# Recurrent weights prepared inside attention, and router logits in four column tiles

## The edit

The weights of the recurrence are loaded at the start of attention into memory that later holds `XU`/`XT`, and VectorE makes their parts in attention's first batch, at given groups. TensorE does the two small steps of the search for the largest element there too. The condition's weights are loaded in the feed-forward. In the recurrent block VectorE splits the first input ahead of its other setup, and TensorE does the input products before the condition's. The router's inputs are loaded in the recurrent block; its logits come from 8 products with 32 weight columns (8 used) as the stationary side, one column tile for each 512 tokens, and are copied and turned back.

```diff
+class Recurrent: ...   # holds U, Wx, scales, largest, Cv, cond at fixed addresses

 def attend(...):
             def _(sp):
+                for dst, src, done in ((Uf, rec.u_h, u_in), (Wf, rec.w_x, w_in)):
+                    sp.dma_start(dst, src.rearrange("(k p) n -> p k n", p=P)).then_inc(done, 16)
...
                 def between(g):
+                    if g == 3:
+                        pe.wait_ge(largest_ready, 1)
+                        pe.transpose(bank(7, 0, P)[0:1, :], rec.largest[:, 2:3], ident[:]).then_inc(largest_mm, 1)
+                    if g == 5:
+                        pe.wait_ge(largest_ready, 2)
+                        pe.matmul(bank(7, P, P + 1), ones, row, start=True, stop=True).then_inc(largest_mm, 1)
+                    if g == 8:
+                        pe.wait_ge(largest_ready, 3)
...
+                def find_largest():
+                    dve.wait_ge(u_in, 16)
+                    dve.tensor_reduce(rec.largest[:, 0:1], Uf..., AX.X, ALU.max)
+                def find_smallest():
+                    link(dve.tensor_reduce(rec.largest[:, 1:2], Uf..., AX.X, ALU.min))
+                    link(dve.tensor_scalar(rec.largest[:, 1:2], rec.largest[:, 1:2], -1.0, None, ALU.mult))
+                    dve.memset(ones, 1.0)
+                    dve.tensor_tensor(rec.largest[:, 2:3], ..., ALU.max).then_inc(largest_ready, 1)
+                def bound_largest():    # waits for largest_mm 1; two small operations
+                def find_factors():     # waits for largest_mm 2; a copy and eight small operations
+                def part_u(n):          # n = 0: U high (128x1536); n = 1: U low
+                def part_w(n):          # n = 0..3: W high, rest, middle, low (128x1536 each)
...
                     if g and n % 4 == 0:
                         copy_o(g // 4 - 1)
+                    if g == 1:
+                        find_largest()
+                    if g == 2:
+                        find_smallest()
+                    if g == 3:
+                        bound_largest()
+                    if g == 5:
+                        find_factors()
+                    if g in (6, 7):
+                        part_u(g - 6)
+                    if 12 <= g < 16:
+                        part_w(g - 12)

 def feed_forward(...):
+                sp.dma_start(rec.Cv[:], rec.c_v.rearrange("(k p) n -> p k n", p=P)).then_inc(rec.loaded, 16)
+                sp.dma_start(rec.cond[:], rec.cond_t.rearrange("(k p) b -> p k b", p=P)).then_inc(rec.loaded, 16)

 def gru(...):
-                # loads of Uf, Cv, cond, bias, Wf
+                sp.dma_start(bias[:], b_v...).then_inc(bias_in, 16)
+                router.load(sp)         # WR, cond, bias of the router
...
-                PIECES = [(condition, (g, m)) for g in (1, 0, 2) for m in range(2)]
-                PIECES += [(project, (g, m, k, wp, xp)) ...]
+                PIECES = [(project, (g, m, k, wp, xp)) ...]
+                X_PIECES = len(PIECES)
+                PIECES += [(condition, (g, m)) for g in (1, 0, 2) for m in range(2)]
...
                 pe.wait_ge(x_split, 4)
-                for piece, where in PIECES:
+                for n, (piece, where) in enumerate(PIECES):
+                    if n == X_PIECES:
+                        pe.wait_ge(v_ready, 4)
                     piece(0, *where)
...
-                # ScalarE and VectorE: search for the largest, scale factors, parts of U and W, then the sum V, then split_x
+                for n in range(4):
+                    split_x(0, n)
+                # the memsets as before
+                dve.wait_ge(bias_in, 16)
+                dve.tensor_scalar(bias[:], bias[:], SUMS, None, ALU.mult).then_inc(prep, 1)
+                # the sum V in three parts as before, SUMS folded into its first operation
+                for n in range(4):
+                    split_x(1, n)

 def shared_and_routed(...):
-                # loads of WR, cond, bias
...
-                for t in range(T):
-                    for k in range(2):
-                        mm = pe.matmul(PS[:, 0, t * NE:t * NE + NE], XT[:, k, t * P:t * P + P], WR[:, k, :],
+                for k in range(2):
+                    for n in range(BLOCKS):
+                        mm = pe.matmul(PS[n * COLS:n * COLS + COLS, 0, :], WC[:, k, :], XT[:, k, n * N:n * N + N],
                                        start=(k == 0), stop=(k == 1), skip_group_check=True)
                 mm.then_inc(logit_mm, 1)
+                pe.wait_ge(logits_copied, 1)
+                for t in range(TB):
+                    mm = pe.transpose(PS[:, 7, t * P:t * P + P], LT[:, t * P:t * P + P], ident[:])
+                mm.then_inc(logits_turned, 1)
...
-                # rank, zero and pick rows made before the logits are in
+                link(dve.memset(WC[:], 0.0))
+                dve.wait_ge(r_in, 48)
+                dve.tensor_copy(WC[:, :, 0:NE], WR[:, 0:2, :])
+                # cond_rep, split_x(0)
+                dve.wait_ge(logit_mm, 1)
+                dve.tensor_copy(LT[:], PS[:, 0, :]).then_inc(logits_copied, 1)
+                # rank, zero, pick rows, then CL
+                dve.wait_ge(logits_turned, 1)
+                for n in range(BLOCKS):
+                    ins = dve.tensor_tensor(SEL[:, n * TB:n * TB + TB, :], turned[:, n, :, 0:NE],
+                                            CL[:].unsqueeze(1).broadcast_to([P, TB, NE]), ALU.add)
```

More of the change, by code:

```diff
@@ L616, in _, with __init__, attend @@
                         head_factors(columns, dve, SSH[:], T3, HR[:], HT[:], HF[:, 0:NT, :], lambda: None)
-def attend(nc, w_o, b_o, w_f1, w_f2, ada, X, QKV, HF, C, XU, ident, residual, ff_in, counts):
+class Recurrent:
+    SUMS, SMALL, LARGE = 2.0 ** 6, 2.0 ** 3, 2.0 ** 14
+    EXPONENT = 0x7F800000
+    TOP = 229344
+    def __init__(self, nc, w_x, u_h, c_v, cond_t, loaded):
+        self.w_x, self.u_h, self.c_v, self.cond_t, self.loaded = w_x, u_h, c_v, cond_t, loaded
+        at = self.TOP - 6144
+        self.U = nc.alloc_sbuf_tensor_at("u_parts", [P, 2, 2, 3 * D], F16, offset=at)
+        at -= 9216
+        self.Wx = nc.alloc_sbuf_tensor_at("w_x_parts", [P, 3, 2, 3 * D], BF16, offset=at)
+        self.scales = nc.alloc_sbuf_tensor_at("scales", [P, 4], F32, offset=at - 32)
+        self.largest = nc.alloc_sbuf_tensor_at("largest", [P, 3], F32, offset=at - 64)
+        self.Cv = nc.alloc_sbuf_tensor_at("c_v_sb", [P, 2, 3 * D], F32, offset=at - 64 - 6144)
+        self.cond = nc.alloc_sbuf_tensor_at("cond_v", [P, 2, B], F32, offset=at - 96 - 6144)
+def attend(nc, w_o, b_o, w_f1, w_f2, ada, X, QKV, HF, C, XU, XT, ident, residual, ff_in, counts, rec):
     G = B * 16
@@ L650, in attend @@
         T3 = sb("qkv_cols_rest", [P, 4, 3 * (B - 1) * NT])
-        HRR, HTR, LTR = (sb(name, [P, (B - 1) * NT, 3 * H]) for name in ("head_rsqrt_rest", "head_tmp_rest", "log_tmp_rest"))
+        HRR, HTR = (sb(name, [P, (B - 1) * NT, 3 * H]) for name in ("head_rsqrt_rest", "head_tmp_rest"))
+        flat_xt, raw = XT[:].rearrange("p k n -> p (k n)"), 2 * 3 * D
+        Uf, Wf = (flat_xt[:, n * raw:(n + 1) * raw].rearrange("p (k n) -> p k n", k=2) for n in range(2))
+        LTR = flat_xt[:, 2 * raw:2 * raw + (B - 1) * NT * 3 * H].rearrange("p (n h) -> p n h", h=3 * H)
+        ones, row = flat_xt[0:1, 2 * raw + 768:2 * raw + 768 + P], flat_xt[0:1, 2 * raw + 896:2 * raw + 897]
         PS = ctx.enter_context(nc.psum_tensor("ps_attn", [P, 8, 512], F32))
@@ L937, in copy_q @@
                     dve.tensor_copy(QT[:, i % 2, :, j * P:j * P + P], bank(7, 0, D).rearrange("p (c t) -> p c t", c=2)).then_inc(q_copied, 1)
+                U, Wx = rec.U, rec.Wx
+                power, factor_u, factor_h, undo = (rec.scales[:, n:n + 1] for n in range(4))
+                def find_largest():
+                    dve.wait_ge(u_in, 16)
+                    dve.tensor_reduce(rec.largest[:, 0:1], Uf.rearrange("p k n -> p (k n)"), AX.X, ALU.max)
+                def find_smallest():
+                    link(dve.tensor_reduce(rec.largest[:, 1:2], Uf.rearrange("p k n -> p (k n)"), AX.X, ALU.min))
+                    link(dve.tensor_scalar(rec.largest[:, 1:2], rec.largest[:, 1:2], -1.0, None, ALU.mult))
+                    dve.memset(ones, 1.0)
+                    dve.tensor_tensor(rec.largest[:, 2:3], rec.largest[:, 0:1], rec.largest[:, 1:2], ALU.max).then_inc(largest_ready, 1)
@@ new lines, in bound_largest @@
+                def bound_largest():
+                    dve.wait_ge(largest_mm, 1)
+                    link(dve.tensor_reduce(row, bank(7, 0, P)[0:1, :], AX.X, ALU.max))
+                    dve.tensor_scalar(row, row, 2.0 ** -6, 2.0 ** 23, ALU.max, ALU.min).then_inc(largest_ready, 1)
+                def find_factors():
+                    dve.wait_ge(largest_mm, 2)
+                    dve.tensor_copy(power, bank(7, P, P + 1)).then_inc(largest_ready, 1)
+                    dve.wait_ge(largest_ready, 3)
```

(135 more changed lines are left out.)

76 lines of the change are left out of this document (13 added, 63 removed).

## The program it belongs to

```python
x = x + L0(x, cond)   # hyperbolic attention block: 16 heads, feed-forward of 1024
x = x + L1(cond, x)   # GRU over the 512 tokens
x = x + L2(x, cond)   # 2 shared and 8 routed experts, top 2
x = x + L3(x, cond)   # 4 gated experts and a shared one

# L1, per step
z = sigmoid(x_t @ W_z + h @ U_z + cond @ C_z + b_z)
r = sigmoid(x_t @ W_r + h @ U_r + cond @ C_r + b_r)
hh = tanh(x_t @ W + (r * h) @ U + cond @ C + b)
h = (1 - z) * h + z * hh

# L2, the router
s = sigmoid(concat(x, t_emb) @ W_router.T)      # [2048, 8]
topk_idx = top_k(s + router_bias, 2)
gates = s[topk_idx] / sum(s[topk_idx])
```

## Baseline

| | |
|---|---|
| time, median of 3 | 2202.37 us |
| profiled execution: time, span | 2203.93 us, 2202.2 us |
| TensorE matmul busy | 2039.3 us (93%) |
| VectorE busy | 1565.4 us (71%) |
| ScalarE busy | 845.7 us (38%) |
| mean granted TensorE clock, whole span | 0.731 |
| granted clock, 500 to 548 us | 0.57, TensorE busy 22.60 of 48 us |
| granted clock, 548 to 1560 us (the steps) | 0.50, TensorE busy 1006.49 of 1012 us |
| granted clock, 130 to 150 us (attention) | 1.00, TensorE busy 19.74 of 20 us |

### One profiled run, no edit

One profiled execution on the slowest core, in us unless ns is written; L12 is line 12 of the kernel. 1 busy time (PEld: TensorE's weight loads), 2 busy tenths in 40 slices (PEclk: granted clock), 3 DMA queues, 4 the chain that ended last, 5 costly groups with the idle time before them and its releaser, 6 DMA issues. The chain is left out here.

```text
span 2202.2 us, 77213 instructions
## 1 busy us (share of the span) xinstructions
PE 2039.3 (93%) x31937; PEld 1613.3 (73%) x31937; DVE 1565.4 (71%) x8082; ACT 845.7 (38%) x2979; POOL 0.2 (0%) x4
## 2 busy tenths in 40 slices
PE   6799966864999999999999999999899999899998
PEld 3423235753888888888888888888777777678887
DVE  5756585666888888888888888887565655665665
ACT  2477644563333333333333333333122222366664
POOL 0000000000000000000000000000000000000000
PEclk9899988995555555555555555555699999999999
DMA  2000100001000000000000000000100000021320
GB/s 104 6 3 1 39 1 13 1 1 54 14 13 9 13 14 9 14 14 13 9 13 13 9 13 14 4 4 4 40 1 1 1 1 0 2 77 39 115 77 39
DMA packets 25592, 44.55 MB, mean 20 GB/s; under 512 B 4244, under 2 KB 17172, under 8 KB 24984
## 3 DMA queue, kind: packets, MB, share of 16 engines
q1 hardware_dynamic: 25240, 39.62, 5.5%
HBM read 37.52 MB, written 2.10 MB: 18 GB/s over the span
## 5 line engine op out<-in xcount | busy, mean ns | idle before, releaser
L1701 PE MATMUL gate_sums<-x_parts,w_x_parts 128*128 128x64 bf16 x2304 | 267.6, 230 | 0.0
L1778 ACT ACTIVATE states<-gate_sums 128x8 f32<-128x8 f32 x512 | 92.7, 181 | 429.9 <-PE gate_sums L1721 429.9
L1721 PE MATMUL gate_sums<-kept_parts,u_parts 128*128 128x4 f16 x6144 | 245.8, 168 | 0.0
L1721 PE MATMUL gate_sums<-state_parts,u_parts 128*128 128x4 f16 x6144 | 244.0, 167 | 0.0
L1721 PEld LDWEIGHTS gate_sums<-kept_parts,u_parts 128*128 128x128 f16 x6144 | 203.4, 105 | 23.7
L1721 PEld LDWEIGHTS gate_sums<-state_parts,u_parts 128*128 128x128 f16 x6144 | 212.7, 105 | 0.0
L1721 PE MATMUL gate_sums<-reset_terms,u_parts 128*128 128x4 f16 x4096 | 191.4, 169 | 3.9 <-DVE reset_terms L1913 1.1
L1721 PE MATMUL gate_sums<-fresh_terms,u_parts 128*128 128x4 f16 x4096 | 191.9, 169 | 1.5 <-DVE fresh_terms L1926 0.7
L1721 PEld LDWEIGHTS gate_sums<-fresh_terms,u_parts 128*128 128x128 f16 x4096 | 149.0, 105 | 50.4 <-DVE fresh_terms L1926 1.6
L1721 PEld LDWEIGHTS gate_sums<-reset_terms,u_parts 128*128 128x128 f16 x4096 | 148.5, 105 | 42.2 <-DVE reset_terms L1913 10.7
L1783 ACT ACTIVATE fresh_factors<-gate_sums 128x8 f32<-128x8 f32 x512 | 93.0, 182 | 212.2 <-PE gate_sums L1721 212.2
(11 more groups left out here) (474 smaller groups left out, 4343.7 us busy)
## 6 DMA issues: line engine op xcount, KB each, us to landing
e_weights_raw<-in_l SPq DMA_DIRECT2D x16, 1024.0 KB, 7.5
next_weights<-in_l SPq DMA_DIRECT2D x28, 256.0 KB, 2.7
x_tokens<-in_x SPq DMA_DIRECT2D x1, 2048.0 KB, 12.1
qkv<-in_l SPq DMA_DIRECT2D x2, 1024.0 KB, 6.3
next_raw<-in_l SPq DMA_DIRECT2D x2, 1024.0 KB, 6.9
out_t<-xt SPq DMA_DIRECT2D x2, 1024.0 KB, 3.9
w_ada_sb<-in_l SPq DMA_DIRECT2D x1, 1536.0 KB, 6.6
w_qkv_sb<-in_l SPq DMA_DIRECT2D x1, 768.0 KB, 13.5
```

The lines of the kernel that those rows point to most:

```text
L1701: pe.matmul(gate(half, g)[:, :, m, :], Wx[:, wp, k, w], XP[:, half, xp, k, :].rearrange("p (t b) -> p t b", b=B), start=False, stop=False, ...
L1721: mm = pe.matmul(out[:, m, :], U[:, u, k, w], columns[:, k, :], start=False, stop=last, skip_group_check=True)
L1778: act.activation(HS[:, s, :, :, 2], gate(half, 1)[:, t, :, :], ACT.Sigmoid, scale=1.0 / SUMS).then_inc(r_ready, 1)
```

## On the chip

The kernel now needs 1.0% less time.

The changed kernel takes 2180.51 us (median of 4 runs, 2179.31 to 2182.58) where the kernel before takes 2202.94 us (4 runs): 22.4 us less, a ratio of 0.9899 with a 95% interval of 0.9886 to 0.9911, so the saving lies between about 20 and 25 us. The profiled executions are 24.7 us apart in span, 2202.2 against 2177.5 us, since the one of before is among its slower runs and the one of after is the fastest of its four.

What follows compares the result with a forecast made beforehand. The kernel was taken as bound by what TensorE waits for before the recurrence's serial chain and before the experts, with attention's first batch held by TensorE. 2202.4 - 19 - 11 + 3.7 = 2176 us, range 2169 to 2184.

Steps and rivals of the forecast that it cites:

- The start of the recurrence: Start of the recurrent block: the first step's products begin at 520.5 instead of 539.5 us, so 19 us are saved.
- the sum of the condition: Recurrent block, before the first step: this chain starts at 514.9 us and ends at 519.5.
- Attention's payment: Attention's first batch: TensorE waits 2.7 us in its fourth group for VectorE's search; 1 us allowed for later parts, 3.7 paid.
- The strongest case for a slower kernel: Recurrence: reordered products lengthen each of 512 steps by 3%, costing 30 us, ending near 2207; chance of slower 0.02.
- The router's half: Router, before the experts: with the loads gone and logits in column tiles, a net 11 us is saved.
- The four column tiles: Router's logits: about 3.4 us if these overlap, in two rounds.
- The first activation: Experts' start: slips to 1575 us as VectorE makes selection rows after the copy; a full clock would have had 1572.6.

## Afterwards

### Why the prediction was right in its direction and its range, and which step was off

**The main cause.** The kernel is 22.4 us faster (2180.51 against 2202.94 us) chiefly because the recurrence no longer begins with the preparation of its weights. From the recurrent block's first load to the first product of its first step the profile shows 29.70 us before and 9.88 us after. With the router put back as it was, and only the recurrent half of the change in place, the kernel took 2188.8 us where the kernel before took 2203.8: this half is worth 15.0 us (about 11 to 18) with all that attention pays for it. The prediction had 19 saved less 3.7 paid, 15.3. That the two figures are so close is in part luck: the profiles show 19.8 saved and 2.5 paid, and 1.8 us lost elsewhere in that run, in the steps and at the experts' start.

**The start of the recurrence: right, in its parts too.** It said that the sum of the condition would become what the first step waits for and would start 5.04 us behind the block's first load; it started 5.14 behind (516.98 against 511.84). TensorE then waited 3.09 us for its result. The saving was 19.8 us for 19; the first step begins 0.24 us behind the end of that chain, where 1.0 had been allowed.

**Attention's payment: right in mechanism, and a part was missed.** The prediction had TensorE wait 2.7 us in its fourth group, since the loops of VectorE and TensorE meet where TensorE must turn the largest elements, and it waited 2.49. It did not have the clock: after that wait TensorE was granted 0.51 of full speed (1.2 GHz) for some 3 us, and eight weighted products took 1.94 us for 1.06. The Trainium skill describes this in "TensorE: Matmul & The Clock Gate", section "HAM oscillation — how this bites in real kernels", for a kernel that waits about 3 to 5 us for a DMA between its bursts: TensorE is throttled again and the next burst starts cold. The trace agrees in kind, with 0.94 granted in the wait and 0.51 behind it, but here a wait of 2.49 us was enough. The delay was 4.3 us after the fourth copy and 2.5 us at the recurrence, so 1.8 of it was made up in between, and the 3.7 us allowed were enough. With the search spread over later groups, so that TensorE met finished results, there was no wait, the granted clock stayed at 1.00 there, and the way from attention's start to the recurrent block took 404.8 us in place of 407.6. That kernel took 2176.7 us, 3.8 less than the changed kernel; 1.3 us of the difference arose at the start of the experts' stage, which its edit does not touch.

**The steps: no change.** The strongest case for a slower kernel was that reordered input and condition products lengthen each of the 512 steps by 3%, some 30 us. From one group of products in the first step to the same group in the last it took 1018.84 us before and 1018.78 after. Four further kernels with the new order took 1019.3 to 1020.1 us in one profiled execution each, so the steps grew by 1.3 us at most.

**The router's half: right sign, the term that was mis-sized.** The prediction gave it 11 us. It is worth 7.4 (22.4 for the whole change less 15.0 for the recurrent half alone) to 8.3 us (2188.77 less 2180.51, the kernels without and with it). Its first steps came as forecast. The four column tiles, groups of 32 columns of the array, overlap: sixteen passes of 512 columns, of about 1.06 us each, were done in 3.42 us together, where 3.4 was estimated. The Trainium skill has the same in "TensorE: Matmul & The Clock Gate", section "Why this matters for your kernels": small outputs laid in distinct column groups run together; the trace agrees with these 3.42 us. The first activation was forecast at 1575 and, brought to the old time by the 17.91 us by which the stage starts earlier, it came at 1574.5. Up to the second layer's first product 11.5 us were saved. Two losses stood behind that point in the trace, and the prediction had neither:

- The experts' tiles moved in memory, because the router's tensors are now allocated ahead of them and the turned logits need a new tile. Products with the split inputs went from a mean of 393 to 397 ns, and the stretch between first and last turn of the gates (the transposes of the picked gates, 16 in the stage) from 249.3 to 251.9 us. The kernel before, with nothing but these addresses, was 2.95 us slower (2206.73 against 2203.78), with the same 251.9. In the changed kernel with the inputs 64 bytes higher the stretch went back to 249.3. This loss, 2.6 us, is shown.
- In the changed kernel's trace TensorE was idle for 2.39 us before the second layer's first product, and the products that follow ran at 1.2 GHz up to about 1562.9: a pair took 1.05 us in place of 0.63. By the first turn of the gates 9.73 us were left of the 11.5. This loss is not a fixed cost of the change: in three other executions with the same router products (one with the search spread out, one with the inputs 64 bytes higher, one with VectorE's selection rows ahead of the copy of the logits) the clock rose later, the gap was 0.6 us or less and the gates were turned 32.8 to 33.1 us behind the stage's first load, where the changed kernel's trace has 34.4 and the kernel before 44.1. Why the clock rose at different times is not shown. As two of these three have the selection rows in the old place, moving them is not shown to have gained anything (that kernel took 2178.4 us, 2.1 less, with overlapping intervals).

So in the profiles the way from the stage's first load to the first turn of the gates is 11.1 us shorter (33.0 for 44.1), or 9.7 where the clock is lost as well; less 2.6 for the addresses the router's half is worth 8.5 or 7.1 us. The times say 7.4 to 8.3. The time missed its centre by 4.5 us (2180.5 for 2176): 2.7 to 3.6 of it is this term, and the range of 2169 to 2184 held it.

### What to carry to other kernels

Work moved off the start of a serial stage into an earlier, busier one is won nearly whole, if the engine that receives it has gaps and the engine that must answer in between is not made to wait: here a search whose steps stood two to three groups too early cost 2.8 of the 19.8 us. When an engine waits more than a moment, read the granted clock of the stretch behind the wait too, as the wait was only part of its price in both places where it occurred. When an experiment moves a time by a microsecond or two, look in its trace whether the stretch that it edits is the one that moved: here 1.3 us at the experts' start came and went with the clock, in kernels that did not touch it. And when a change adds or moves a tile, compare the mean duration of products that were not touched: a shift of addresses alone cost 2.6 us here, and a pad undid it.

### What the runs showed of the hardware that was not expected

- The place of tiles in SBUF changes the rate of long streams of fp32r products by about 1%: products of the split inputs with the first block of weights take 397 ns with these inputs at 149056 and 393 at 148864 or 149120, and the stretch over all blocks 251.9 or 249.3 us. It held in two pairs of kernels. At 148928 the stretch was 249.1 us, so the offset against 128 bytes is not the rule; the tiles behind the inputs were moved as well in all of these kernels, by some 256 to 2600 bytes, so which tile counts is open.
- TensorE waits of 2.49 us (attention) and 2.39 us (experts) were each followed by products at 1.2 GHz, from a granted clock of 1.00 ahead of both. Three more executions with the same attention show it too: waits of 2.50, 2.53 and 2.04 us, then 0.54, 0.51 and 0.72 between 126.3 and 129.5.
- How soon the clock rises behind the recurrence is not fixed by what TensorE is given. Behind the 64 small router products it rose some 3 us into the experts' products in one trace and some 5 us in another. With the eight wide logit products it rose in one trace within them, and the experts began at full speed; in three others it rose only 3 to 4 us into the experts' products, at 10 to 11 us behind the stage's first load.
